# A new order of work inside each attention step: comparison before evacuation, gather before the one-hot matmul

## The diff under test

The diff changes only the order of each engine's list and two waits. The semaphore for `hot0` is now waited on by ScalarE ahead of its evacuation of `e`; VectorE's comparison waits only for TensorE's transpose (`filled`), no longer for ScalarE (`evacuated`). In TensorE's list `pv` comes before the projections of place 2, and `gather(s - 1)` before the `hot` matmuls. ScalarE copies `v_sel` of unit s - 1 late in step s (before: of unit s - 2 at the start of step s), evacuates `hot` behind it, and does the next exponentials before the projections of place 2. VectorE compares first and does the selected products of unit s - 1 at the end of step s (before: of unit s - 2 at its start). GpSimd does its subtractions in the middle of a tile. No operation is added or left out. The core of the diff:

```diff
@@ order of the shared PSUM banks
-            X_ORDER = X_ORDER + [("e", s, c) for c in parts if now] + jobs_at(s, 1) + jobs_at(s, 2)
-            X_ORDER = X_ORDER + [("hot", s, c) for c in parts if now] + [("pv", s, 0)] * now + jobs_at(s, 3)
+            X_ORDER = X_ORDER + [("e", s, c) for c in parts if now] + jobs_at(s, 1) + [("pv", s, 0)] * now + jobs_at(s, 2)
+            X_ORDER = X_ORDER + [("hot", s, c) for c in parts if now] + jobs_at(s, 3)
@@ def read_out(eng, key)
             evacuated(eng, key)
-            if key[0] == "e":
-                eng.wait_ge(hot0_ready, CHUNKS_BEFORE[key[1]] + key[2] + 1)
@@ ScalarE
-                        if s >= 2:
-
-                            act.wait_ge(gathered, s - 1)
-                            if s - 1 > VSLOTS:
-                                values_used(act, s - 1 - VSLOTS)
-                            nc.scalar.activation(v_sel[:, (s - 2) % VSLOTS, :].rearrange("p (h j d) -> p h j d", h=HC, j=R),
-                                                 gathers[:, :, :, 1, :], ACT.Copy).then_inc(v_out, 1)
                         evacuate_all(s, 0)
...
                                 filled(act, key)
+                                act.wait_ge(hot0_ready, CHUNKS_BEFORE[s] + c + 1)
                                 out(key, chunks(e_blk, s)[:, c, :], x_bank(key), ACT.Copy)
+                        if now and q in (1, 2):
+                            high(seg, q - 1)
                         evacuate_all(s, 1)
-                        evacuate_all(s, 2)
-                        if now:
-                            for c in range(g + 1):
-                                key = ("hot", s, c)
-                                filled(act, key)
-                                out(key, chunks(hot, s)[:, c, :], x_bank(key), ACT.Relu)
-                        ahead = s + 1 < UNITS
-                        if ahead:
+                        if s + 1 < UNITS:
                             exponentials(s + 1)
                         if now:
                             key = ("pv", s, 0)
                             filled(act, key)
                             out(key, pv_t[:, a, :], x_bank(key)[:, 0:P], ACT.Copy)
-                        evacuate_all(s, 3)
+                        evacuate_all(s, 2)
...
-                        if now and q in (1, 2):
-                            high(seg, q - 1)
+                        if 1 <= s <= UNITS:
+                            act.wait_ge(gathered, s)
+                            if s > VSLOTS:
+                                values_used(act, s - VSLOTS)
+                            nc.scalar.activation(v_sel[:, (s - 1) % VSLOTS, :].rearrange("p (h j d) -> p h j d", h=HC, j=R),
+                                                 gathers[:, :, :, 1, :], ACT.Copy).then_inc(v_out, 1)
+                        if now:
+                            for c in range(g + 1):
+                                key = ("hot", s, c)
+                                filled(act, key)
+                                out(key, chunks(hot, s)[:, c, :], x_bank(key), ACT.Relu)
+                        evacuate_all(s, 3)
@@ TensorE: the hot matmuls and gather(s - 1) stood here, in this order, ahead of pv
                         project_all(s, 1)
-                        project_all(s, 2)
-                        if now:
-                            for c in range(g + 1):
-                                dst = free(("hot", s, c))
...
-                        if s:
-                            gather(s - 1)
...
+                        project_all(s, 2)
+                        if s:
+                            gather(s - 1)
+                        if now:
+                            for c in range(g + 1):
+                                dst = free(("hot", s, c))
...
                         project_all(s, 3)
@@ GpSimd, inside terms_of, behind the products of the values (before: behind terms_of)
+                        if r == 1:
+                            window_less(seg, 1)
+                            own_arguments(seg)
+                        if tile + 1 < TILES:
+                            selection_less(tile + 1)
+                        if r == R - 1 and seg + 1 < SEGS:
+                            window_less(seg + 1, 0)
                         for part in meanwhile:
                             part()
                         own_terms(tile, n)
@@ VectorE: def candidates(u, c)
-                        evacuated(dve, ("e", u, c))
+                        filled(dve, ("e", u, c))
@@ VectorE: the step
-                        if selected:
-                            selected_products(s - 2)
-                            selected_scores(s - 2)
...
                         if now:
                             candidates(s, 0)
                             candidates(s, 1)
...
+                        largest(s + 1)
+                        if s % CH == 0 and 4 <= s <= UNITS + 2:
+                            reciprocals((s - 4) // CH)
...
+                        if s % CH and 3 <= s <= UNITS + 1:
+                            tile = (s - 3) // CH
+                            if tile % CH == 0:
+                                window_sum(tile // R, tile % R // 2)
+                            selection_sum(tile)
+                        if 1 <= s <= UNITS:
+                            selected_products(s - 1)
+                            selected_scores(s - 1)
+                        if s % CH == 0 and 2 <= s <= UNITS:
+                            tile = (s - 2) // CH
+                            hide_first(tile)
+                            selection_max(tile)
```

## What the kernel has to compute

```python
sc = jnp.einsum('bhsd,bhnd->bhsn', q, kc) * scale      # scores against block means
pc = msoftmax(sc, cmask)
oc = jnp.einsum('bhsn,bhnd->bhsd', pc, vc)
sel_scores = jnp.where(not_own, pc, -1.0)
top_idx = jax.lax.top_k(sel_scores, NSEL - 1)[1]       # NSEL = 2: the one best block
...
sk = jnp.take_along_axis(kb, idxf, axis=2)             # its 4 keys and 4 values
sv = jnp.take_along_axis(vb, idxf, axis=2)
sf = jnp.einsum('bhsd,bhskd->bhsk', q, sk) * scale
of = jnp.einsum('bhsk,bhskd->bhsd', msoftmax(sf, fmask), sv)
```

## The kernel as it stood

| | |
|---|---|
| measured time, three runs | 1352.45, 1362.77, 1378.55 us; median 1362.77 |
| profiled execution | 1362.75 us |
| its span on the slowest core | 1360.9 us |
| spans of the eight cores | 1347.3 to 1360.9 us |
| TensorE matmul busy | 1109.9 us (82%) |
| VectorE busy | 949.7 us (70%) |
| ScalarE busy | 775.1 us (57%) |
| GpSimd busy | 575.7 us (42%) |
| from 180 to 1230 us: TensorE, VectorE, ScalarE busy | 890.18, 787.94, 676.09 of 1050 us |
| evacuation of one chunk of exponentials, mean | 613 ns |
| mean granted TensorE clock of the slowest core | 0.891 |

### One profiled run, no edit

One profiled execution on the slowest core, in us unless ns is written; L12 is line 12 of the kernel. 1 busy time (PEld: TensorE's weight loads), 2 busy tenths in 40 slices (PEclk: granted clock), 3 DMA queues, 4 the chain that ended last, 5 costly groups with the idle time before them and its releaser, 6 DMA issues.

```text
span 1360.9 us, 22936 instructions; the slowest of 8 cores (1347.3 to 1360.9 us)
## 1 busy us (share of the span) xinstructions
PE 1109.9 (82%) x7652; PEld 781.9 (57%) x7652; DVE 949.7 (70%) x1889; ACT 775.1 (57%) x2365; POOL 575.7 (42%) x984
## 2 busy tenths in 40 slices
PE   3877588988897888888987888788888987886798
PEld 1544355656565656556665666556655665565576
DVE  2452367767876787687858786778677858687786
ACT  2232357756675666566655666576657655664233
POOL 1211055454545454554536454545454535354310
PEclk9976569979998999889987899799979997898799
DMA  3000000000000000000000000000000000001000
GB/s 107 16 1 19 5 1 8 1 9 3 8 2 8 5 21 1 9 1 9 1 9 1 24 1 9 1 9 1 9 1 9 2 8 1 8 1 48 16 9 24
DMA packets 8035, 14.54 MB, mean 11 GB/s; under 512 B 1208, under 2 KB 3968, under 8 KB 7792
## 3 DMA queue, kind: packets, MB, share of 16 engines
q1 hardware_dynamic: 7920, 13.08, 3.0%
HBM read 6.80 MB, written 2.10 MB: 7 GB/s over the span
## 4 chain that ended last, share of the span: by engine, by line
PE 45%; DVE 21%; ACT 18%; issue 5%; DMA 1%; POOL 1%; DVEq 0%; ACTq 0%; POOLq 0%
PE ps L1318 9%; DVE hot L1719 5%; ACT e_tok L1102 5%; PE ps L1284 3%; PE ps L1313 3%; DVE prod L1727 3%; PE ps L1373 3%; ACT v_sel L1124 3%; DVE lg L1733 3%; DVE hn_head L1843 3%; PE ps L1361 3%; PE ps L1348 2%; PE ps L1249 2%; PE ps L1221 2%; PE ps L1260 2%
## 5 line engine op out<-in xcount | busy, mean ns | idle before, releaser
L1318 PE MATMUL ps<-kv_part,hot 128*128 128x256 f32 x1280 | 228.8, 328 | 1.2 <-DVE prod L1727 1.2
L1039 ACT ACTIVATE hot<-ps 128x512 fp32r<-128x512 f32 x192 | 112.5, 598 | 194.0 <-PE ps L1361 194.0
L1318 PEld LDWEIGHTS ps<-kv_part,hot 128*128 128x128 f32 x1280 | 194.5, 214 | 20.8 <-issue 1.4
L1727 DVE TENSOR_TENSOR prod<-ps,qs 128x512 f32<-128x512 f32 x128 | 88.5, 691 | 157.7 <-ACT v_sel L1124 157.6
L1102 ACT ACTIVATE e_tok<-ps,neg_max 128x128 f32<-128x128 f32 (+1 forms) x384 | 155.9, 426 | 29.2 <-DVE neg_max L1710 29.2
L1284 PE MATMUL ps<-k_mean,big_a 32*128 32x256 f32 (+1 forms) x1024 | 159.8, 390 | 7.9 <-ACT e_tok L1102 7.3
L1361 PE MATMUL ps<-hot,trib 128*128 128x512 bf16 x192 | 79.0, 411 | 104.7 <-DVE hot L1719 104.4
L1719 DVE TENSOR_SCALAR hot<-ps,e_top 128x512 bf16<-128x512 f32 x192 | 137.7, 739 | 30.1 <-ACT e_blk L1039 28.7
L970 POOL TENSOR_TENSOR terms<-v_sel,pt 128x512 f32<-128x512 f32 x126 | 143.7, 1202 | 4.8
L1782 DVE TENSOR_REDUCE o_tok<-terms 128x256 f32<-128x1792 f32 (+1 forms) x64 | 141.3, 2208 | 0.4 <-POOL terms L1490 0.4
L1039 ACT ACTIVATE e_blk<-ps 128x512 f32<-128x512 f32 x192 | 115.2, 613 | 36.2 <-PE ps L1348 35.5
(11 more groups left out here) (239 smaller groups left out, 2344.3 us busy)
## 6 DMA issues: line engine op xcount, KB each, us to landing
kv_prev<-kv SPq DMA_DIRECT2D x16, 254.0 KB
w<-nsa_w SPq DMA_DIRECT2D x1, 1050.0 KB
w<-nsa_w SPq DMA_DIRECT2D x2, 525.0 KB, 3.9
kv<-x SPq DMA_DIRECT2D x2, 512.0 KB, 6.8
x_store<-v_sel SPq DMA_DIRECT2D x2, 512.0 KB, 2.7
own_prod<-moe_w SPq DMA_DIRECT2D x2, 512.0 KB, 4.9
qs<-x_store SPq DMA_DIRECT2D x2, 512.0 KB, 4.7
out<-kv SPq DMA_DIRECT2D x4, 256.0 KB, 2.0
```

Of the source, the lines that this page charges most:

```text
L1039: ins = nc.scalar.activation(dst, src, func, **kw)
L1318: last = nc.tensor.matmul(dst, one, kv_part[:, c, part, a * HC + h, :], start=(c == 0 and part == 0), stop=(c == g and part == PARTS - 1))
L1727: nc.vector.tensor_tensor(prod[:, u % 2], gathers[:, :, :, 0, :], q.unsqueeze(2).broadcast_to([P, HC, R, DH]), ALU.mult).then_inc(kdot_rea ...
```

## Forecast, written ahead of the run

No engine was taken as full; a round trip through TensorE, VectorE and ScalarE set each step. Saving about 0.8 us on each of 128 steps, 100 us, gave 1265 us, between 1190 and 1345.

## On the chip

Run time went up by 1.8%.

The changed kernel takes 1384.66 us, the median of 4 runs (1380.18 to 1400.42); the kernel before took 1359.3 us in the 4 runs beside it. The ratio is 1.018, with a 95% interval of 1.0132 to 1.0228: slower by 1.8%, clear of noise, though the interval leaves open whether it is more than 2%. The forecast was 1265.

The account below looks back on a forecast made before the run.

Parts of the forecast that it names:

- the evacuation of the exponentials: ScalarE's evacuation moves behind VectorE's comparison, ahead of pv and the gather; it enters the round trip with 0.6 us.
- the hot matmul: TensorE, between comparison and gather: with its hand-over it moves behind the gather and takes about 0.9 us off the trip.
- The step that failed: From comparison to gather: about 0.9 us leaves with the hot matmul, 0.6 us enters for evacuating the exponentials.
- a trip: Round trip through TensorE, VectorE and ScalarE, copy to copy, said to set a step: 8.73 us, about 1.3 us saved.
- The earlier copy: ScalarE's copy of v_sel follows the gather at once, no longer behind older work: about 1.0 us leaves the trip.
- That VectorE would be free: VectorE's products after ScalarE's copy: no change was forecast from the start of the copy to the products.
- the sentence on the other side: Strongest opposite case: TensorE's new wait for the exponentials, about 1.5 us per step for 0.8 before; about 1390 us.
- earlier subtractions: GpSimd's subtractions, in the opposite case: they delay the terms; no size of their own was given.
- The sums: 1.3 us in four or five of eight steps, half in the others: about 0.8 us on 128 steps, 100 us.
- the falling clock: Opposite case: TensorE's clock falls more often in its new wait for the exponentials; no size of its own was given.
- The steadier TensorE: Possible small extra gain: 16 gather matmuls took 3.58 us at a granted clock of 0.72, 2.24 at 1.00.

## Afterwards

### Why the prediction was wrong

**The outcome.** The forecast was a gain of 100 us; the kernel became 1.8% slower. The main cause is that pv, and with it the gather behind it, now waits for the evacuation of the exponentials: 161.3 us of TensorE standing still, 14.9 us when pv (and its copy on ScalarE) is moved behind the gather and the hot matmuls, and 61.0 us less time with that one move. The change is three changes in one, and two of them lose more than the third gains. Each one alone in the kernel before: the new lists of TensorE, ScalarE and VectorE 0.9723 of its time (1329.67 us beside 1362.22), the comparison ahead of the evacuation 1.0187 (1382.75 beside 1360.15), GpSimd's new list 1.0319 (1414.25 beside 1362.22). Their product is 1.022; the whole change measured 1.018 (1.0132 to 1.0228). That they multiply so well is partly luck, since each cost depends on the rest: GpSimd's list costs 52.0 us in the kernel before, 32.7 us in the changed one and 14.1 us in the changed one with the two waits put back. Taken out of the changed kernel one at a time, GpSimd's list gives back 32.7 us and the two waits 40.9 us, and each then leaves a kernel faster than the one before, by 0.6% and 1.5%.

**The step that failed: from the comparison to the gather.** The prediction followed a trip from one copy of the gathered values to the next: copy, products, comparison, gather, next copy. It took 0.9 us out of it for the hot matmul and put 0.6 us in for the evacuation, the length of that instruction: 0.3 us less between the comparison and the gather. Measured, this leg grew by 1.10 us, from a mean of 0.83 to 1.93 us. TensorE's work in it says why: 0.53 us more of standing still, 0.55 us for pv's own matmuls, which the sum had at nothing, and 0.24 us more of projections, against 0.24 us for the hot matmul that left; it had not taken 0.9 us of this leg, since part of it ran beside the second comparison. With pv behind the gather the leg is 0.22 us.

**The evacuation was sized by its length, not by its wait.** ScalarE evacuates only when VectorE has compared, and it stands 229.0 us for that in all; pv, ahead of the gather in TensorE's list, stands for ScalarE, 161.3 us, where the hot matmul's wait was 104.4. With pv moved behind the gather and the hot matmuls, that wait was 14.9 us and the kernel took 1323.68 us, though ScalarE stood just as long (233.5 us). Projections of place 1 and of place 2 used to run ahead of the wait; now those of place 2 come behind it.

**The earlier copy did what it was to do.** From the end of the gather to the copy the mean fell from 1.95 to 0.13 us, more than the 1.0 us that was forecast; 0.61 us of that is lost again, because VectorE is more often at something else when the copy ends (0.65 to 1.26 us from the start of the copy to the products; in 51 of 126 trips they start more than 0.3 us after its end, before in one). That VectorE would be free was assumed too, but its lateness alone doesn't make a kernel slow: with pv behind the gather the products start later still (1.51 us), and the kernel takes 1323.68 us. Single trips mislead here. A short one after the change takes 7.13 us, one before 8.81, but 1.42 of these 1.68 us are the gather, 2.16 us instead of 3.58, at a granted clock of 1.00 instead of 0.56. Of the rest, the next copy comes 1.20 us sooner behind the gather, and the gather starts 0.93 us later behind the comparisons, which end at 661.99 in the short trip and at 650.03 in the one before:

```profile
648.63 1.40 DVE L1719 TENSOR_SCALAR hot<-ps,e_top 128x512 bf16<-128x512 f32 x2
```

**GpSimd was left to the sentence on the other side.** The prediction named its earlier subtractions there, without a price. They wait for VectorE's maximum of the next tile, and the own terms that VectorE needs for this tile queue behind them. VectorE's wait for these terms rose from 0.4 to 39.8 us; with GpSimd's old list in the changed kernel it was 3.6 us, and in the kernel before the new list alone made it 47.0 us and cost 52.0 us. The share of GpSimd's busy time, 42%, said nothing of that: it is idle on a wait while others wait for it.

**The sums.** Full savings of 1.3 us in four or five steps of eight and half of them in the others make 1.0 us per step and 130 us, not the 0.8 and 100 us that the prediction went on with. That is not why it failed: without the two losses the new lists gain 32.5 us, 0.25 us per step.

**The other side was named rightly, at 1390 us.** Its mechanism, the wait of TensorE through VectorE and ScalarE, the falling clock and the late terms, is what the runs showed: spread over 128 steps, 1.26 us of waiting at pv (1.5 was said) where 0.82 was lost before (0.8). The closeness of its time is luck in part: 0.7 us more in each of 128 steps would be 90 us, not the 27 from the kernel before to 1390, and the earlier copy, which gains part of it back, isn't in that sentence. At 1.8% the outcome lies within 2%, which was given 0.15.

**The clock went the other way.** The steadier TensorE that might have added a little did not come: the dies ran at 0.881 and 0.887, below 0.897 and 0.895, and the gather took 2.28 us in the mean, as before. (Over the slow gather of 3.58 us itself the granted clock was 0.56, not the 0.72 that the prediction gave for a wider stretch.) Of two trips in a row after the change, the one of 12.36 us had a granted clock of 0.71, the one of 7.13 us 1.00.

**What stays open.** Why the two waits cost 1.9% in the old lists, where pv lies behind the gather, isn't settled: ScalarE stood 263.5 us behind the comparison there and VectorE 15.1 us longer for the copy, but most of the longer time (17.5 of 18.8 us) showed as TensorE's busy time at a lower clock; of the legs of a mean trip only the one from the comparisons to the gather grew by more than 0.1 us, from 0.83 to 1.03. How much of the 61.0 us is pv's wait and how much its own matmuls on the trip was not separated either. The kernel with pv behind the gather and GpSimd's old list, which keeps neither of the two losses, was not run. A kernel in which both engines read the bank as soon as it is filled wasn't tried. The Trainium skill ("PSUM — Partial Sum Buffer", PSUM bank collisions raise a hardware error) says that two engines may not access the same bank and partitions at once, reads included, so one of the two readers has to go first; no run here shows what happens otherwise.

### What to carry to other kernels

When two engines read the same buffer in turn, the second inherits every delay of the first one's whole list: put the reader first that is on time, or make sure that nothing urgent hangs on the second. Price a moved wait by how late the engine that releases it comes in the present trace, not by the length of the instruction that moves, and count what else comes with it onto the path. In an in-order list, an operation that waits for something later than its neighbours delays all that stand behind it, also on an engine that is 58% idle.

### What was not expected of the hardware

TensorE's busy time (the ends of matmuls are modelled in this profile) changes though the work stays the same. With GpSimd's list put back in the changed kernel it was 1092.7 us, with the three lists alone 1087.8 us, and 1109.9 us in the kernel before, for the same 7652 matmuls. Its idle time (span less busy) hardly differs between these three: 250.9, 244.8 and 251.0 us. So most of the 28.3 us between the spans of the lists alone (1332.6) and of the kernel before (1360.9) shows as shorter matmuls: the mean of the 1280 gather matmuls fell from 328 to 309 ns, with the two dies at 0.903 and 0.909 instead of 0.897 and 0.895.
